# Mixture-of-experts stage: first layer in transposed form, its routed weights read from DRAM block by block

## The chip, the cores and the metric

One core of one Trainium2 chip runs the whole program. The metric is the device time of one execution in microseconds (us), the median of three runs for the kernel before.

## The reference

The program takes 6250 nodes with 256 features each. It normalises them, adds a graph attention layer over 100000 edges and a mixing layer, normalises again, and ends in a mixture of experts with one shared expert, which sees every node, and eight routed experts, of which each node takes its best two. Only that last part is touched:

```python
gelu = lambda t: jax.nn.gelu(t, approximate=False)
shared = gelu(x @ W1s + b1s) @ W2s + b2s
...
h = gelu(jnp.einsum('bsd,edf->bsef', x, W1p) + b1p)
priv = jnp.einsum('bsef,efd->bsed', h, W2p) + b2p
routed = jnp.einsum('bsed,bse->bsd', priv, mask)
return shared + routed
```

W1 takes 256 features to 1024 hidden values (1 MB in float32 for one expert), W2 takes 1024 back to 256 (1 MB).

## The kernel before

The program is a row of stages, each in a block of its own. The last two are `route` (which node goes to which expert, in which slot) and `experts`. The table of blocks that `route` leaves tells the expert of each block of 128 rows: 49 blocks of the shared expert (nodes in order) and then 105 blocks of routed slots, 154 in all.

In `experts` each engine runs its own program over the blocks, two buffers deep, and semaphores set the order. **PE** (line 1711, `body`) does, for block s: `turn(s + 2)`, two transposes of the token rows into `pX`; `first_layer(s + 1, j=0)`; `turn_hidden(s)`; `first_layer(s + 1, j=1)`; `second_layer(s)`. The first layer (L1676) holds the 128x128 turned tokens in the array and moves 512 columns of weights through it, two accumulating matmuls for each half j; its result has tokens on the partitions. So **DVE** copies each half out of PSUM to `hidden` (L1589), PE turns it in eight 128x128 transposes (L1684) into `pG`, and **ACT** reads that for the GELU with the bias (L1648) and writes `hiddenT`, which the second layer (L1692) takes in eight accumulating matmuls. DVE then adds the bias and, for a routed block, multiplies by the gate (L1594, L1604).

Where tokens come from: for shared blocks SP loads them (L1510), stores the results (L1518) and loads the residual rows (L1514). For routed blocks POOL gathers them with an indirect DMA (L1539) and adds the results to the rows of the sum with another (L1550), each add behind the landing of the one before. Ahead of that POOL scatters the slots of all choices (L1529, 98 indirect DMAs).

All weights lie in SBUF: `w_up` and `w_down` hold nine experts each. The shared expert is loaded by SP in `route` (L1356); ACT issues the loads of the eight routed experts, four DMAs each (L1326, L1327, L1329, L1330), at the start of its program in `experts` (L1653), ahead of its first GELU. The routed blocks wait for the counted landing of all of them (`all_in`).

Of the kernel before, what the change touches and what calls it, by code (L numbers as in the profile page):

```python
# [30 lines left out]
ACT = mybir.ActivationFunctionType  # L31
AX = mybir.AxisListType
ds = bass.ds
IndexOn = bass.IndirectOffsetOnAxis

P = 128
N, D = 6250, 256
E = 100000
H, HD = 8, 32
X, F = 8, 1024  # L40
DK = D // P
# [39 lines left out]
def freed(t):  # L81

    return t + 1
# [60 lines left out]
class Kernel:  # L144
# [22 lines left out]
    def sb(self, stack, name, shape, dt=F32):  # L167
        return stack.enter_context(self.nc.sbuf_tensor(self.unique(name), shape, dt))
# [1150 lines left out]
def load_weights(k, queue, experts):  # L1319

    shared = ("L0_ffn_W1s", "L0_ffn_b1s", "L0_ffn_W2s", "L0_ffn_b2s")
    routed = ("L0_ffn_W1p", "L0_ffn_b1p", "L0_ffn_W2p", "L0_ffn_b2p")
    for e in experts:
        u, c1, d, c2 = (k.ins[n] if e == X else k.ins[n][e] for n in (shared if e == X else routed))
        landed = k.shared_in if e == X else k.routed_in
        queue.dma_start(k.w_up[:, e, :, :], u.rearrange("(c p) f -> p c f", p=P)).then_inc(landed, 16)  # L1326
        queue.dma_start(k.w_down[:, e, :, :], d.rearrange("(c p) n -> p c n", p=P)).then_inc(landed, 16)  # L1327
        with k.nc.allow_non_contiguous_dma("short bias columns"):
            queue.dma_start(k.b_up[:, e, :], c1.rearrange("(c p) -> p c", p=P)).then_inc(landed, 16)  # L1329
        queue.dma_start(k.b_down[:, e, :], c2.partition_broadcast(P)).then_inc(landed, 16)  # L1330
# [118 lines left out]
def experts(k):  # L1449
# [10 lines left out]
    rows_i, rows_f = sb("slot_rows", [P, BLK, 2]), sb("slot_rows_f", [P, 2, BLK])  # L1460
    tokens, gates = sb("tokens_of_block", [P, RB], I32), sb("gates_of_block", [P, RB, 1])
    x2, yb = sb("x2_in", [P, 2, D]), sb("result_plus_bias", [P, 2, D])
    xt, hp, ht, y = (sb(n, [P, 2, w]) for n, w in (("tokensT", DK * P), ("hidden", F), ("hiddenT", FK * P), ("result", D)))
    HF = F // 2
    px, pw = k.ps(st, "pX", [P, 512]), k.ps(st, "pSlots", [P, 512])
    ph = [k.ps(st, f"pH{j}", [P, 512]) for j in range(2)]
    pg = [k.ps(st, f"pG{j}", [P, 512]) for j in range(2)]
    py = [k.ps(st, f"pY{j}", [P, 512]) for j in range(2)]
    x_in, x2_in, x_got, stored, added = ([k.sem(f"p8_{n}{b}") for b in range(2)] for n in (
        "tokens", "x2", "tokens_gathered", "stored", "added"))  # L1470
    filled, tok_in, tok_s, tok_pe, x_own, own = (k.sem("p8_" + n) for n in (
        "slots_filled", "slot_rows", "slot_columns", "slots_turned", "index", "dve"))
    tab_in, tx, xt_s, up, hp_s, th, gl, dn, y_s = (k.sem("p8_" + n) for n in (
        "table", "turned", "tokensT", "up", "hidden", "hidden_turned", "gelu", "down", "result"))

    SLOTS_AT, FIRST = NT // 2 - 6, NT // 2 - 1
    assert NT % 2 == 1 and NB % 2 == 0
# [24 lines left out]
    with nc.Block() as block:  # L1502
        @block.sync
        def _(sp):
            sp.dma_start(tabs[:, :], k.block_d).then_inc(tab_in, 16)
            prime(k, sp, stored)

            def load(t, b, rows, i):
                sp.wait_ge(tx, freed(t))
                sp.dma_start(xg[:, b, :], k.x2n_d[ds(t * P, P), :]).then_inc(x_in[b], 16)  # L1510

            def load_x2(t, b, rows, i):
                sp.wait_ge(y_s, freed(t))
                sp.dma_start(x2[:rows, b, :], k.x2_d[ds(t * P, rows), :]).then_inc(x2_in[b], 16)  # L1514

            def store(t, b, rows, i):
                sp.wait_ge(y_s, done(t))
                sp.dma_start(k.acc_d[ds(t * P, rows), :], y[:rows, b, :]).then_inc(stored[b], 16)  # L1518

            pipeline(sp, (0, load), (4, store), (2, load_x2))  # L1520

        @block.gpsimd
        def _(pool):
# [55 lines left out]
        def _(dve):  # L1579
# [2 lines left out]

                dve.tensor_copy(xt[:, b, :], px[:, 0:DK * P]).then_inc(xt_s, 1)

            def hidden(s, b):
                dve.wait_ge(th, 2 * freed(s))
                for j in range(2):
                    dve.wait_ge(up, 2 * s + j + 1)
                    dve.tensor_copy(hp[:, b, j * HF:(j + 1) * HF], ph[j][:, :]).then_inc(hp_s, 1)  # L1589

            def result(s, b, i, shared):
                e = dve.value_load(tabs[0:1, ds(s, 1)], min_val=0, max_val=X)
                dve.wait_ge(dn, done(s))
# [13 lines left out]
            def head():  # L1607
                dve.sem_inc(y_s, CREDIT)
                dve.wait_ge(sh_in, 64)
                dve.wait_ge(tab_in, 16)  # L1610
                turn(0, 0)
                turn(1, 1)
                hidden(0, 0)

            def body(s, b, i):

                shared = s < NT if isinstance(s, int) else not phase
                if not (isinstance(s, int) and s == NB - 2):
                    turn(s + 2, b)
                hidden(s + 1, 1 - b)  # L1620
                result(s, b, i, shared)

            phase = []
# [9 lines left out]

            def routed():
                phase.append("routed")
                dve.wait_ge(all_in, 64 * X)

            steps(dve, head, body, lambda: result(NB - 1, 1, NB // 2 - 1, False), slots, routed)

        @block.scalar  # L1640
        def _(act):
            def gelu(s, b):
                e = act.value_load(tabs[0:1, ds(s, 1)], min_val=0, max_val=X)  # L1643
                act.wait_ge(dn, freed(s))
                for c in range(FK):
                    if c % 4 == 0:
                        act.wait_ge(th, 2 * CREDIT + 2 * s + c // 4 + 1)
                    nc.scalar.activation(ht[:, b, c * P:(c + 1) * P], pg[c // 4][:, c % 4 * P:(c % 4 + 1) * P], ACT.Gelu,  # L1648
                                         bias=b1[:, ds(e, 1), c]).then_inc(gl, 1)

            act.sem_inc(gl, FK)
            act.wait_ge(sh_in, 64)
            load_weights(k, act, range(X))  # L1653
            act.wait_ge(tab_in, 16)
            steps(act, lambda: None, lambda s, b, i: gelu(s, b), lambda: gelu(NB - 1, 1),
                  routed=lambda: act.wait_ge(all_in, 64 * X))

        @block.tensor
        def _(pe):
# [8 lines left out]
                    last = nc.tensor.transpose(px[:, c * P:(c + 1) * P], xg[:, b, c * P:(c + 1) * P], k.ident[:, :])  # L1668
                last.then_inc(tx, 1)

            def first_layer(s, b, e, j):
                pe.wait_ge(xt_s, s + 1)
                if not (isinstance(s, int) and s == 0):
                    pe.wait_ge(hp_s, 2 * s)
                for c in range(DK):
                    last = nc.tensor.matmul(ph[j][:, :], xt[:, b, c * P:(c + 1) * P],  # L1676
                                            w1[:, ds(e, 1), c, j * HF:(j + 1) * HF], start=c == 0, stop=c == DK - 1)
                last.then_inc(up, 1)

            def turn_hidden(s, b):  # L1680
                pe.wait_ge(hp_s, 2 * s + 2)
                pe.wait_ge(gl, FK * s + FK)
                for c in range(FK):
                    last = nc.tensor.transpose(pg[c // 4][:, c % 4 * P:(c % 4 + 1) * P], hp[:, b, c * P:(c + 1) * P], k.ident[:, :])  # L1684
                    if c % 4 == 3:
                        last.then_inc(th, 1)

            def second_layer(s, b, e):
                pe.wait_ge(y_s, freed(s))
                for c in range(FK):  # L1690
                    pe.wait_ge(gl, FK * s + FK + c + 1)
                    last = nc.tensor.matmul(py[b][:, 0:D], ht[:, b, c * P:(c + 1) * P], w2[:, ds(e, 1), c, :],  # L1692
                                            start=c == 0, stop=c == FK - 1)
                last.then_inc(dn, 1)
# [4 lines left out]
            def head():  # L1699
                pe.sem_inc(tx, CREDIT)  # L1700
                pe.sem_inc(dn, CREDIT)
                pe.sem_inc(th, 2 * CREDIT)
                pe.wait_ge(sh_in, 64)
                pe.wait_ge(tab_in, 16)
                turn(0, 0, 0, True)
                turn(1, 1, 0, True)
                e = expert(0)
                first_layer(0, 0, e, 0)
                first_layer(0, 0, e, 1)

            def body(s, b, i):

                e0, e1 = expert(s), expert(s + 1)
                if not (isinstance(s, int) and s == NB - 2):
                    turn(s + 2, b, i + 1, s + 2 < NT if isinstance(s, int) else not phase)
                first_layer(s + 1, 1 - b, e1, 0)
                turn_hidden(s, b)
                first_layer(s + 1, 1 - b, e1, 1)
                second_layer(s, b, e0)

            def slots():
                pe.wait_ge(tok_s, 1)
# [5 lines left out]

            def routed():
                phase.append("routed")  # L1730
                pe.wait_ge(all_in, 64 * X)

            def tail():
                turn_hidden(NB - 1, 1)
                second_layer(NB - 1, 1, expert(NB - 1))

            steps(pe, head, body, tail, slots, routed)
# [5 lines left out]
def build(nc, ins, out):  # L1743
# [26 lines left out]
    message(k)  # L1770
    update(k)
    wide.close()
    k.w_up, k.w_down = sb("w_up", [P, X + 1, DK, F]), sb("w_down", [P, X + 1, FK, D])
    k.b_up, k.b_down = sb("b_up", [P, X + 1, FK]), sb("b_down_rows", [P, X + 1, D])
    k.shared_in, k.routed_in = k.sem("shared_weights_in"), k.sem("routed_weights_in")
    route(k)
# [28 lines left out]
```

## Time and profile before

| | us |
|---|---|
| runs shown | 3942.18, 3957.94, 3971.58 |
| median | 3957.94 |
| span of the profiled execution, first to last instruction | 3973.7 |
| granted TensorE clock, mean over that span | 0.809 of 2.4 GHz |

| engine | busy us | share of the span |
|---|---|---|
| PE (matmul) | 2850.0 | 72% |
| PEld (weight load) | 1811.5 | 46% |
| POOL | 2007.2 | 51% |
| DVE | 1894.9 | 48% |
| ACT | 707.5 | 18% |

The profiled execution has no other time than its span, which is 15.8 us above the median of the runs. PE is the matrix unit, PEld its loading of the stationary operand, DVE the vector engine, ACT the activation engine, POOL the GpSimd engine, SP the engine that here only issues DMAs; a "q" after an engine's name is its instruction queue (ACTq issuing a DMA). A float32 matmul appears as two records of PE and two of PEld, a transpose as one of each. Busy shares are means over stages with very different limits, so the argument goes by stage.

### The profile page before, as it was taken

The numbers are of one execution on the slowest core, as the hardware profiler recorded it, in microseconds if no ns is written. First come the engines' busy times: TensorE is split into PE (matmuls) and PEld (weight loads), VectorE is DVE, ScalarE is ACT, GpSimd is POOL, SyncE is SP. The second block draws the span as 40 slices with busy tenths as digits, with TensorE's granted clock in tenths as the row PEclk, the third lists the DMA queues.
The fourth block names the chain that finished last, engine by engine and source line by source line (L and its number), as shares of the span: only waits on it lengthen the run. The fifth ranks groups of instructions, "written<-read, shape, count | busy, mean of one in ns | idle before, by whom it ended". The sixth has DMA issues, their size and how long they took to land. (4 is left out here: it accounts for less than half of the span.)

```text
span 3973.7 us, 59507 instructions
## 1 busy us (share of the span) xinstructions
PE 2850.0 (72%) x11724; PEld 1811.5 (46%) x11725; DVE 1894.9 (48%) x3949; ACT 707.5 (18%) x2323; POOL 2007.2 (51%) x2164
## 2 busy tenths in 40 slices
PE   4478799930005666666666659817999999999996
PEld 3257444410003434343434336604666676666664
DVE  4369666639506555555555544522333333333331
ACT  2223122200000000000000002302332222222221
POOL 1478777765006777777777752354000333333332
PEclk8899799965556676667676655958999999999998
DMA  4200000001003333333333372364111121212123
GB/s 146 51 3 2 3 3 3 3 11 38 16 25 86 104 104 104 102 104 105 104 104 105 104 82 75 120 147 99 51 48 48 35 34 32 34 32 33 33 33 83
DMA packets 238560, 243.16 MB, mean 61 GB/s; under 512 B 126807, under 2 KB 203175, under 8 KB 237606
## 3 DMA queue, kind: packets, MB, share of 16 engines
q0 software_dynamic: 82800, 152.14, 16.8%
q1 hardware_dynamic: 135766, 72.86, 6.7%
q10 hardware_dynamic: 19968, 17.86, 2.1%
q8 instruction: 10, 0.16, 0.0%
q14 instruction: 16, 0.13, 0.0%
HBM read 195.23 MB, written 53.86 MB: 63 GB/s over the span
## 5 line engine op out<-in xcount | busy, mean ns | idle before, releaser
L1162 PE MATMUL pSum<-group_weighted,group_onehot 128*128 128x264 f32 x1760 | 754.2, 583 | 631.7 <-DVE group_weighted L1133 418.1
L1097 POOL DMA_INDIRECT group_feat<-feat_rows,group_records x880 | 883.5, 1004 | 309.7 <-issue 255.2
L1162 PEld LDWEIGHTS pSum<-group_weighted,group_onehot 128*128 128x128 f32 x1760 | 451.4, 278 | 934.2 <-issue 854.8
L1692 PE MATMUL pY<-w_down,hiddenT 128*128 x2464 | 559.1, 380 | 71.8 <-ACT hiddenT L1648 71.4
L531 POOL DMA_INDIRECT gathered_el<-el_rows,gather_index x476 | 520.0, 1092 | 159.3 <-issue 136.5
L1676 PE MATMUL pH<-w_up,tokensT 128*128 x1232 | 581.9, 595 | 0.5 <-issue 0.5
L1692 PEld LDWEIGHTS pY<-w_down,hiddenT 128*128 128x128 f32 x2464 | 467.8, 190 | 203.4 <-issue 147.3
L1648 ACT ACTIVATE hiddenT<-pG,b_up 128x128 f32<-128x128 f32 x1232 | 334.3, 383 | 771.3 <-PE pG L1684 771.1
L1550 POOL DMA_INDIRECT sum_rows<-result,sum_index x105 | 167.9, 1599 | 440.6 <-DVE result L1604 419.5
L1589 DVE COPY hidden<-pH 128x512 f32<-128x512 f32 x308 | 212.8, 691 | 361.5 <-PE pH L1676 361.5
L1133 DVE TENSOR_TENSOR group_weighted<-group_feat,group_records 128x512 f32<-128x512 f32 x440 | 303.0, 689 | 156.5 <-DMA group_feat<-feat_rows,group_records 154.8
L1108 ACT ACTIVATE group_weighted<-group_records 128x16 f32<-128x16 f32 x440 | 94.9, 216 | 1230.3 <-DMA group_records<-edge_rows 619.8
L1594 DVE TENSOR_TENSOR result_plus_bias<-pY,b_down_rows 128x256 f32<-128x256 f32 x154 | 65.3, 424 | 517.2 <-PE pY L1692 517.2
L1130 DVE TENSOR_SCALAR group_onehot<-node_numbers,group_records 128x128 f32 x880 | 223.5, 306 | 160.3 <-issue 157.4
L1143 DVE TENSOR_TENSOR node_sums<-node_sums,pSum 128x264 f32 x440 | 186.3, 423 | 198.6 <-PE pSum L1162 198.4
L1676 PEld LDWEIGHTS pH<-w_up,tokensT 128*128 128x128 f32 x1232 | 211.0, 191 | 150.1 <-issue 150.0
L1536 POOL COPY token_index<-tokens_of_block 128x1 int32 (+1 forms) x105 | 76.8, 731 | 349.4 <-PE pX L1668 349.4
L1684 PEld LDWEIGHTS pG<-ident,hidden 128*128 128x128 f32 x1232 | 144.3, 141 | 80.8 <-issue 80.7
L1684 PE MATMUL pG<-ident,hidden 128*128 128x128 f32 x1232 | 159.7, 273 | 0.0
L1539 POOL DMA_INDIRECT tokens<-x2n_rows,token_index x105 | 105.4, 1004 | 87.0 <-POOL token_index L1536 85.0
L666 DVE TENSOR_REDUCE exp_stage<-pP 128x8 f32<-128x392 f32 x162 | 91.7, 566 | 73.1 <-PE pP L813 72.9
L590 DVE TENSOR_TENSOR onehot_lo<-iota_bf,dst_lo 128x2176 bf16<-128x2176 bf16 x49 | 118.0, 2407 | 0.3 <-issue 0.3
(345 smaller groups left out, 3049.5 us busy)
## 6 DMA issues: line engine op xcount, KB each, us to landing
group_feat<-feat_rows,group_records POOLq DMA_INDIRECT x880, 2.8
w_up<-in_L_ffn_W1p ACTq DMA_DIRECT2D x8, 1024.0 KB, 11.5
w_down<-in_L_ffn_W2p ACTq DMA_DIRECT2D x8, 1024.0 KB, 14.4
gathered_el<-el_rows,gather_index POOLq DMA_INDIRECT x476, 2.3
group_records<-edge_rows SPq DMA_DIRECT2D x440, 10.0 KB, 1.8
tokens<-x2n_rows SPq DMA_DIRECT2D x49, 128.0 KB, 2.1
out<-sum_rows POOLq DMA_DIRECT2D x5, 1250.0 KB, 13.4
xn<-in_x SPq DMA_DIRECT2D x4, 1536.0 KB
```

Of the source, the lines that this page charges most:

```text
L531: pool.indirect_dma_start(got[:, b, c, :], None, k.el_d[:, :], IndexOn(ap=idx[:, b, c:c + 1], axis=0)).then_inc(g_land[b], 16)
L1097: pool.indirect_dma_start(feat[:, u, j, :], None, k.feat_d[:, :], IndexOn(ap=rec[:, u, at:at + 1].bitcast(I32), axis=0)).then_inc(feat_in[ ...
L1130: dve.tensor_scalar(oh[:, u, j, :], nodes[:, ds(tile[u] * P, P)], rec[:, u, j * R + H:j * R + H + 1], None, ALU.is_equal)
L1133: last = dve.tensor_tensor(wt[:, u, :, 0:D].rearrange("p j (h c) -> p j h c", h=H), feat[:, u, :, :].rearrange("p j (h c) -> p j h c", h=H ...
L1143: dve.tensor_tensor(k.agg[:, ds(tile[u], 1), :], k.agg[:, ds(tile[u], 1), :], ps[u][:, 0:GF].unsqueeze(1), ALU.add).then_inc(sum_done, 1)
L1162: last = nc.tensor.matmul(ps[u][:, 0:GF], oh[:, u, j, :], wt[:, u, j, :], start=j == 0, stop=j == GJ - 1)
L1550: pool.indirect_dma_start(k.acc_d[:, :], IndexOn(ap=sidx[:, b, :], axis=0), y[:, b, :], None, compute_op=ALU.add).then_inc(added[b], 16)
L1589: dve.tensor_copy(hp[:, b, j * HF:(j + 1) * HF], ph[j][:, :]).then_inc(hp_s, 1)
L1648: nc.scalar.activation(ht[:, b, c * P:(c + 1) * P], pg[c // 4][:, c % 4 * P:(c % 4 + 1) * P], ACT.Gelu, bias=b1[:, ds(e, 1), c]).then_inc( ...
L1676: last = nc.tensor.matmul(ph[j][:, :], xt[:, b, c * P:(c + 1) * P], w1[:, ds(e, 1), c, j * HF:(j + 1) * HF], start=c == 0, stop=c == DK - 1)
L1684: last = nc.tensor.transpose(pg[c // 4][:, c % 4 * P:(c % 4 + 1) * P], hp[:, b, c * P:(c + 1) * P], k.ident[:, :])
L1692: last = nc.tensor.matmul(py[b][:, 0:D], ht[:, b, c * P:(c + 1) * P], w2[:, ds(e, 1), c, :], start=c == 0, stop=c == FK - 1)
```

## The change

The first layer now holds a 128x128 piece of the weights in the array and moves the 128 turned tokens through it. For each of eight groups of 128 hidden values two matmuls accumulate over the 256 features, and the result already has hidden values on the partitions: it lands in `ph[b][j]` where ACT reads it. The DVE copy, the eight transposes and their semaphores are gone. The GELU signals after four groups, and the second layer waits for all eight of its block before its first matmul.

`w_up` in SBUF keeps the shared expert alone. For a routed block SP loads the 1 MB of its expert's W1 from DRAM into one of two buffers (`w1r`): the first two at the start of the stage, ahead of the token loads, each later one when the first layer that used the buffer two blocks earlier has ended.

```diff
@@ -1323,7 +1323,8 @@
     for e in experts:
         u, c1, d, c2 = (k.ins[n] if e == X else k.ins[n][e] for n in (shared if e == X else routed))
         landed = k.shared_in if e == X else k.routed_in
-        queue.dma_start(k.w_up[:, e, :, :], u.rearrange("(c p) f -> p c f", p=P)).then_inc(landed, 16)
+        if e == X:
+            queue.dma_start(k.w_up[:, :, :], u.rearrange("(c p) f -> p c f", p=P)).then_inc(landed, 16)
         queue.dma_start(k.w_down[:, e, :, :], d.rearrange("(c p) n -> p c n", p=P)).then_inc(landed, 16)
         with k.nc.allow_non_contiguous_dma("short bias columns"):
             queue.dma_start(k.b_up[:, e, :], c1.rearrange("(c p) -> p c", p=P)).then_inc(landed, 16)
@@ -1460,18 +1461,17 @@
     rows_i, rows_f = sb("slot_rows", [P, BLK, 2]), sb("slot_rows_f", [P, 2, BLK])
     tokens, gates = sb("tokens_of_block", [P, RB], I32), sb("gates_of_block", [P, RB, 1])
     x2, yb = sb("x2_in", [P, 2, D]), sb("result_plus_bias", [P, 2, D])
-    xt, hp, ht, y = (sb(n, [P, 2, w]) for n, w in (("tokensT", DK * P), ("hidden", F), ("hiddenT", FK * P), ("result", D)))
-    HF = F // 2
+    xt, ht, y = (sb(n, [P, 2, w]) for n, w in (("tokensT", DK * P), ("hiddenT", FK * P), ("result", D)))
+    w1r = sb("w_up_of_block", [P, 2, DK, F])
     px, pw = k.ps(st, "pX", [P, 512]), k.ps(st, "pSlots", [P, 512])
-    ph = [k.ps(st, f"pH{j}", [P, 512]) for j in range(2)]
-    pg = [k.ps(st, f"pG{j}", [P, 512]) for j in range(2)]
+    ph = [[k.ps(st, f"pH{b}_{j}", [P, 512]) for j in range(2)] for b in range(2)]
     py = [k.ps(st, f"pY{j}", [P, 512]) for j in range(2)]
...
+            def load_w1(s, b):
+                e = sp.value_load(tabs[0:1, ds(s, 1)], min_val=0, max_val=X - 1)
+                sp.dma_start(w1r[:, b:b + 1, :, :], ins["L0_ffn_W1p"][ds(e, 1), :, :].rearrange("e (c p) f -> p e c f", p=P)).then_inc(w1_in[b], 16)
+
+            sp.wait_ge(tab_in, 16)
+            load_w1(NT, 1)
+            load_w1(NT + 1, 0)
             pipeline(sp, (0, load), (4, store), (2, load_x2))
+            sp.wait_ge(up, 2 * NT + 2)
+            load_w1(NT + 2, 1)
+            with sp.Fori((NT + 3) // 2, NB // 2) as i:
+                for b in range(2):
+                    sp.wait_ge(up, 4 * i + 2 * b - 2)
+                    load_w1(2 * i + b, b)
 
...
-            def hidden(s, b):
-                dve.wait_ge(th, 2 * freed(s))
-                for j in range(2):
-                    dve.wait_ge(up, 2 * s + j + 1)
-                    dve.tensor_copy(hp[:, b, j * HF:(j + 1) * HF], ph[j][:, :]).then_inc(hp_s, 1)
 
...
-                hidden(0, 0)
...
-                hidden(s + 1, 1 - b)
...
-                dve.wait_ge(all_in, 64 * X)
+                dve.wait_ge(all_in, 48 * X)
...
                 act.wait_ge(dn, freed(s))
                 for c in range(FK):
                     if c % 4 == 0:
-                        act.wait_ge(th, 2 * CREDIT + 2 * s + c // 4 + 1)
-                    nc.scalar.activation(ht[:, b, c * P:(c + 1) * P], pg[c // 4][:, c % 4 * P:(c % 4 + 1) * P], ACT.Gelu,
-                                         bias=b1[:, ds(e, 1), c]).then_inc(gl, 1)
-
-            act.sem_inc(gl, FK)
+                        act.wait_ge(up, 2 * s + c // 4 + 1)
+                    last = nc.scalar.activation(ht[:, b, c * P:(c + 1) * P], ph[b][c // 4][:, c % 4 * P:(c % 4 + 1) * P],
+                                                ACT.Gelu, bias=b1[:, ds(e, 1), c])
+                    if c % 4 == 3:
+                        last.then_inc(gl, 1)
+
+            act.sem_inc(gl, 2 * CREDIT)
...
-                  routed=lambda: act.wait_ge(all_in, 64 * X))
+                  routed=lambda: act.wait_ge(all_in, 48 * X))
...
-            def first_layer(s, b, e, j):
+            def first_layer(s, b, i, shared):
+
                 pe.wait_ge(xt_s, s + 1)
-                if not (isinstance(s, int) and s == 0):
-                    pe.wait_ge(hp_s, 2 * s)
-                for c in range(DK):
-                    last = nc.tensor.matmul(ph[j][:, :], xt[:, b, c * P:(c + 1) * P],
-                                            w1[:, ds(e, 1), c, j * HF:(j + 1) * HF], start=c == 0, stop=c == DK - 1)
-                last.then_inc(up, 1)
-
-            def turn_hidden(s, b):
-                pe.wait_ge(hp_s, 2 * s + 2)
-                pe.wait_ge(gl, FK * s + FK)
-                for c in range(FK):
-                    last = nc.tensor.transpose(pg[c // 4][:, c % 4 * P:(c % 4 + 1) * P], hp[:, b, c * P:(c + 1) * P], k.ident[:, :])
-                    if c % 4 == 3:
-                        last.then_inc(th, 1)
+                if not shared:
+                    pe.wait_ge(w1_in[b], 16 * (i - NT // 2 + b))
+                for j in range(2):
+                    pe.wait_ge(gl, 2 * s + j + 1)
+                    for c in range(4 * j, 4 * j + 4):
+                        for q in range(DK):
+                            w = w1[:, q, c * P:(c + 1) * P] if shared else w1r[:, b, q, c * P:(c + 1) * P]
+                            last = nc.tensor.matmul(ph[b][j][:, c % 4 * P:(c % 4 + 1) * P], w, xt[:, b, q * P:(q + 1) * P],
+                                                    start=q == 0, stop=q == DK - 1)
+                    last.then_inc(up, 1)
 
             def second_layer(s, b, e):
                 pe.wait_ge(y_s, freed(s))
+                pe.wait_ge(gl, 2 * CREDIT + 2 * s + 2)
                 for c in range(FK):
-                    pe.wait_ge(gl, FK * s + FK + c + 1)
                     last = nc.tensor.matmul(py[b][:, 0:D], ht[:, b, c * P:(c + 1) * P], w2[:, ds(e, 1), c, :],
                                             start=c == 0, stop=c == FK - 1)
                 last.then_inc(dn, 1)
@@ -1699,24 +1703,19 @@
             def head():
                 pe.sem_inc(tx, CREDIT)
                 pe.sem_inc(dn, CREDIT)
-                pe.sem_inc(th, 2 * CREDIT)
                 pe.wait_ge(sh_in, 64)
                 pe.wait_ge(tab_in, 16)
                 turn(0, 0, 0, True)
                 turn(1, 1, 0, True)
-                e = expert(0)
-                first_layer(0, 0, e, 0)
-                first_layer(0, 0, e, 1)
+                first_layer(0, 0, 0, True)
 
             def body(s, b, i):
 
-                e0, e1 = expert(s), expert(s + 1)
+                e = expert(s)
                 if not (isinstance(s, int) and s == NB - 2):
                     turn(s + 2, b, i + 1, s + 2 < NT if isinstance(s, int) else not phase)
-                first_layer(s + 1, 1 - b, e1, 0)
-                turn_hidden(s, b)
-                first_layer(s + 1, 1 - b, e1, 1)
-                second_layer(s, b, e0)
+                first_layer(s + 1, 1 - b, i + b, s + 1 < NT if isinstance(s, int) else not phase)
+                second_layer(s, b, e)
 
...
             def tail():
-                turn_hidden(NB - 1, 1)
                 second_layer(NB - 1, 1, expert(NB - 1))
 
...
-    k.w_up, k.w_down = sb("w_up", [P, X + 1, DK, F]), sb("w_down", [P, X + 1, FK, D])
+    k.w_up, k.w_down = sb("w_up", [P, DK, F]), sb("w_down", [P, X + 1, FK, D])
     k.b_up, k.b_down = sb("b_up", [P, X + 1, FK]), sb("b_down_rows", [P, X + 1, D])
     k.shared_in, k.routed_in = k.sem("shared_weights_in"), k.sem("routed_weights_in")
     route(k)
```

## Rows read from the trace of the kernel before

**Rows 1.** The page: 40 slices, TensorE busy and granted clock, in tenths.
```profile
PE   4478799930005666666666659817999999999996
...
PEclk8899799965556676667676655958999999999998
```

**Rows 2.** Busy time by stage: the start of `experts`, then routed blocks.
```profile
core 0: us, PE busy (x) PEld busy (x) DVE busy (x) ACT busy (x) POOL busy (x), PEclk, DMA share, GB/s
2605.00:2710.00 105.00, 11.94 (x30) 5.27 (x30) 5.47 (x15) 1.49 (x2) 71.64 (x76) 0.55 0.84 179
...
3096.00:3900.00 804.00, 804.00 (x3426) 559.96 (x3425) 260.95 (x503) 219.27 (x808) 300.21 (x400) 1.00 0.20 33
```

**Rows 3.** TensorE in order of time, one routed block (start, duration, what).
```profile
3402.49 3.62 PE L1692 MATMUL pY<-w_down,hiddenT 128*128 x16
3405.95 0.38 PE L1668 MATMUL pX<-ident,tokens 128*128 128x128 f32 x2
3406.16 1.88 PE L1676 MATMUL pH<-w_up,tokensT 128*128 x4
3407.88 1.04 PE L1684 MATMUL pG<-ident,hidden 128*128 128x128 f32 x8
3408.76 1.88 PE L1676 MATMUL pH<-w_up,tokensT 128*128 x4
3410.48 0.81 PE L1692 MATMUL pY<-w_down,hiddenT 128*128 x3
```

**Rows 4.** First GELU and first second layer, in order of time.
```profile
2709.80 2.17 ACT L1648 ACTIVATE hiddenT<-pG,b_up 128x128 f32<-128x128 f32 x8
...
2710.30 5.32 PE L1692 MATMUL pY<-w_down,hiddenT 128*128 x16 [71.39 <-ACT hiddenT L1648]
```

**Rows 5.** ACT's queue: the first and last of its 32 weight DMAs.
```profile
2615.34 0.44 ACTq L1326 DMA_DIRECT2D w_up<-in_L_ffn_W1p  x1
...
2701.61 5.67 ACTq L1330 DMA_DIRECT2D b_down_rows<-in_L_ffn_b2p  x1
```

**Rows 6.** Line 732 in its stage, float32, 128 moving columns, then the next line.
```profile
302.33 0.97 PEld L732 LDWEIGHTS pK<-xnT,w_k 128*128 128x128 f32 x8
302.33 1.15 PE L732 MATMUL pK<-xnT,w_k 128*128 x8
...
303.21 0.25 PEld L740 LDWEIGHTS pE<-ident,expT_stage 128*128 128x128 f32 x2
303.32 0.27 PE L740 MATMUL pE<-ident,expT_stage 128*128 128x128 f32 x1
```

**Rows 7.** Busy time of the stage of line 732; columns as in Rows 2.
```profile
240.00:310.00 70.00, 60.70 (x660) 54.12 (x659) 68.56 (x62) 25.21 (x50) 57.96 (x40) 1.00 0.04 2
```

**Rows 8.** Line 1692 by operation: weight loads, ns minimum, median, maximum.
```profile
L1692 PEld LDWEIGHTS pY<-w_down,hiddenT x2464: 186/190/337, 2710.3 to 3937.2; 128*128 128x128 f32 x190
```

**Rows 9.** Busy time while the shared expert's weights load; columns as in Rows 2.
```profile
2585.00:2590.00 5.00, 0.00 (x0) 0.00 (x0) 4.73 (x9) 0.00 (x0) 0.00 (x0) 0.50 1.03 382
```

**Rows 10.** Line 1326, all nine loads of W1, issue to landing.
```profile
DMA to landing us min/median/max: 5.1/11.5/15.7
```

**Rows 11.** Line 1550, POOL's adds to the sum, issue to landing.
```profile
DMA to landing us min/median/max: 3.7/3.8/4.2
```

**Rows 12.** POOL in order of time, one routed block.
```profile
3400.22 1.60 POOL L1550 DMA_INDIRECT sum_rows<-result,sum_index  x1 [4.15 <-DVE result L1604]
...
3402.84 1.00 POOL L1539 DMA_INDIRECT tokens<-x2n_rows,token_index  x1 [0.81 <-POOL token_index L1536]
3403.84 0.20 POOL L1542 COPY sum_index<-tokens_of_block 128x1 int32 x1
```

**Rows 13.** The page's costliest groups: the copy that goes (count; busy, mean ns).
```profile
L1589 DVE COPY hidden<-pH 128x512 f32<-128x512 f32 x308 | 212.8, 691 | 361.5 <-PE pH L1676 361.5
```

**Rows 14.** TensorE in order of time, the last block.
```profile
3932.62 1.04 PE L1684 MATMUL pG<-ident,hidden 128*128 128x128 f32 x8
3934.03 3.71 PE L1692 MATMUL pY<-w_down,hiddenT 128*128 x16 [0.37 <-DVE result L1604]
```

More of the change, by code:

```diff
@@ L1462, in experts @@
     x2, yb = sb("x2_in", [P, 2, D]), sb("result_plus_bias", [P, 2, D])
-    xt, hp, ht, y = (sb(n, [P, 2, w]) for n, w in (("tokensT", DK * P), ("hidden", F), ("hiddenT", FK * P), ("result", D)))
-    HF = F // 2
+    xt, ht, y = (sb(n, [P, 2, w]) for n, w in (("tokensT", DK * P), ("hiddenT", FK * P), ("result", D)))
+    w1r = sb("w_up_of_block", [P, 2, DK, F])
     px, pw = k.ps(st, "pX", [P, 512]), k.ps(st, "pSlots", [P, 512])
-    ph = [k.ps(st, f"pH{j}", [P, 512]) for j in range(2)]
-    pg = [k.ps(st, f"pG{j}", [P, 512]) for j in range(2)]
+    ph = [[k.ps(st, f"pH{b}_{j}", [P, 512]) for j in range(2)] for b in range(2)]
     py = [k.ps(st, f"pY{j}", [P, 512]) for j in range(2)]
-    x_in, x2_in, x_got, stored, added = ([k.sem(f"p8_{n}{b}") for b in range(2)] for n in (
-        "tokens", "x2", "tokens_gathered", "stored", "added"))
+    x_in, x2_in, x_got, stored, added, w1_in = ([k.sem(f"p8_{n}{b}") for b in range(2)] for n in (
+        "tokens", "x2", "tokens_gathered", "stored", "added", "w_up_of_block"))
     filled, tok_in, tok_s, tok_pe, x_own, own = (k.sem("p8_" + n) for n in (
         "slots_filled", "slot_rows", "slot_columns", "slots_turned", "index", "dve"))
-    tab_in, tx, xt_s, up, hp_s, th, gl, dn, y_s = (k.sem("p8_" + n) for n in (
-        "table", "turned", "tokensT", "up", "hidden", "hidden_turned", "gelu", "down", "result"))
+    tab_in, tx, xt_s, up, gl, dn, y_s = (k.sem("p8_" + n) for n in (
+        "table", "turned", "tokensT", "up", "gelu", "down", "result"))
     SLOTS_AT, FIRST = NT // 2 - 6, NT // 2 - 1
@@ L1730, in routed @@
                 phase.append("routed")
-                pe.wait_ge(all_in, 64 * X)
+                pe.wait_ge(all_in, 48 * X)
             def tail():
-                turn_hidden(NB - 1, 1)
                 second_layer(NB - 1, 1, expert(NB - 1))
```

## The prediction, made before the change was run

> **What bounds the kernel now.** I read four views. The page's slices first [rows 1]: in the last dozen slices TensorE is busy nine tenths and more at a granted clock of nine tenths to full, so in this stage, unlike the earlier ones, the matrix unit itself is the likely bound. The busy time by stage says it outright [rows 2]: over 804 us of routed blocks PE is busy for 804.00 us at clock 1.00, while DVE has 261, ACT 219, POOL 300 and the DMA engines a share of 0.20. In the first 105 us of the stage it is the reverse: PE 11.94 us, DMA share 0.84. Since a pipelined PE can look busy without being at its limit, I next read one block in order of time, by starts and not by durations [rows 3]: second layer from 3402.49 to 3405.95 (3.46 us), token turn to 3406.16 (0.21), first half of the first layer to 3407.88 (1.72), eight transposes to 3408.76 (0.88), second half to 3410.48 (1.72). That is 7.99 us with no gap, and what sets it is the work of PE. The fourth view is the start of the stage: ACT issues its weight DMAs from 2615.34 to 2707.28 [rows 5], only then does its first GELU run, and PE has waited 71.39 us for it [rows 4]. So there are two places where time can come from: 154 blocks on PE (the copy has 308 calls, two for a block [rows 13]), and the wait at the start.
>
> **The work of a block.** What goes: the eight transposes, 0.88 us of PE, and the two copies, 691 ns each [rows 13], which are DVE's and lay beside PE, so they give nothing by themselves. The first layer keeps its multiplications but cuts them otherwise. Before, four matmuls move 512 columns each, eight records in 2 x 1.72 = 3.44 us, 0.43 us a record [rows 3]. After, sixteen matmuls move 128 columns each: 32 records, each with a weight load of its own, where before there were 8 loads. By columns moved alone a record costs 0.43 / 4 = 0.1075 us and the layer again 3.44 us. Whether 32 loads fit beside that is the question that decides this change. In rows 3 nothing answers it, but another stage has exactly the new form: line 732 multiplies float32, 128x128 weights held, 128 columns moved, eight records in a row, at clock 1.00 [rows 6, 7]. Its first load starts at 302.33, the next line's first load at 303.21: 0.88 us for eight load-matmul pairs, 0.110 us each. From first matmul to the next line's first matmul it is 0.99 us, 0.124 each, but that includes the first load, which a running stream hides behind the matmul ahead. I take 0.110, so 32 x 0.110 = 3.52 us, and keep 0.1075 (3.44) and 0.124 (3.96) as ends. The new block is 0.21 + 3.52 + 3.46 = 7.19 us, 0.80 less; by the ends 0.88 or 0.36 less.
>
> The GELU is not in the way. In the new order the first layer of block s is followed by the second layer of s - 1, a turn and the first layer of s + 1, together 7.19 us, before the second layer of s wants its eight pieces, which take ACT 2.17 us [rows 4]. That the second layer waits for all eight and no longer for one costs nothing but at the first block: there it starts 2.17 us after the first piece instead of 0.50, but it then runs in 3.46 us where before it took 5.32, paced by the pieces [rows 4]; the ends meet within 0.2 us.
>
> From the first second layer to that of block 152 there are 152 periods: 152 x 0.80 = 121.6 us (bounds 55 to 134). The last block gains on its own: its transposes started at 3932.62 and the second layer, after the GELU, at 3934.03 [rows 14]; that 1.41 us goes, since its GELU then lies beside the second layer before.
>
> **The streamed weights.** SP now loads 1.05 MB for each routed block. The load for block s is issued when the first layer of s - 2 ends, and is wanted after a second layer, a turn, a first layer, a second layer and a turn: 3.46 + 0.21 + 3.52 + 3.46 + 0.21 = 10.86 us later. The nine loads of this size in the trace landed after 5.1 to 15.7 us, median 11.5 [rows 10]; 5.1 is the one with an empty queue ahead, the rest stood behind other megabytes on ACT's queue. In the routed stretch SP has nothing else to issue and the DMA share is 0.20, so I take 5.1, plus some tenths for SP to read the expert from the table, and no wait. At the rate of 382 GB/s that loads of this kind reached [rows 9] each takes 2.75 us of all 16 engines, 0.38 of a period, so the share goes to about 0.6. What comes under that: POOL's adds, which land in 3.8 us, one behind the other [rows 11], and its gathers. From the issue of an add to POOL being free again it is 3.82 us [rows 12]; even if a whole weight load fell into each add, 3.8 + 2.75 = 6.6 us stays under 7.19. A stall here would be late for PE through the two result buffers. The load for block 51 alone waits behind the last shared stores on SP's queue, once, at most about 2 us, which I leave out.
>
> **The start.** ACT's queue loses its eight W1 loads; 24 DMAs stay. The queue ran 91.9 us for them [rows 5], far more than issuing takes, so it waits on the DMA engines. At the rate of rows 9 eight times 1.05 MB are 22.0 us of transfer, and the two loads that SP now puts ahead take 5.5 us back: 16.5 us gained. Bounds: if W1 was not what held the queue, nothing goes and the 2.1 MB at the stretch's mean 179 GB/s [rows 2] cost 12 us; if time goes by bytes, 1.05 of 2.2 MB per expert are 44 us. I take 16.5, by the clean rate. SP's token loads now stand behind those 2.1 MB and behind the landing of the table; that makes PE's first blocks some 7 us later, under a wait of 71 us that stays some 50 us long.
>
> **The sum.** 121.6 + 1.4 + 16.5 = 139.5 us. The profiled execution's span was 3973.7 us and it has no other time; by it the new span is 3834. Against the median of the runs shown, 3957.94, the time is 3818.4. Differences under 1% (40 us) I count as no change; the runs before spread over 29 us.
>
> **Rivals.**
>
> *The weight loads show.* A load lasts 0.190 us [rows 8], longer than a matmul of 128 columns moves. If it could not run beside a matmul, each record would cost 0.190 + 0.1075 = 0.2975 us, the layer 9.52 us, the block 13.19, and the program 3957.9 + 152 x 5.20 - 18 = 4730 us. It decides from 0.138 us a record, where the layer has eaten the transposes (0.88 / 32 more) and the start's gain. Against it: the second layer's 16 records start 0.216 us apart [rows 3], each with a 0.190 us load, which leaves no room for loading after moving 256 columns; and rows 6 pace at 0.110. The Trainium skill, "TensorE: Matmul & The Clock Gate", section "The mechanism", says that a weight load overlaps a matmul in flight only where the two use different row groups of the array; all loads here use all rows, so by that rule this rival would be the forecast. The trace disagrees, with the 0.216 and the 0.110 us just named. Chance 0.02.
>
> *The pace of line 732 with its first load in it,* 0.124 us a record: 152 x 0.36 + 18 = 73 us gained, 3885 us. It would need the stream to break at each group of eight, as at a wait for the GELU's count in the middle. Chance 0.08.
>
> *The streamed weights come late.* If a load lands after L us, two periods are L + 3.52 us. With the median 11.5 the period is 7.51, 103 routed intervals lose 0.32 each, and the time is 3851. With 15.7 [rows 10] it is 9.61, the loss 249 us and the time 4067: slower than before. It decides from 13.6 us: then the routed period is 8.54 and the 103 x 0.55 us lost there eat the 39 us of the shared blocks and the 18 of start and end. For it: indirect gathers and adds on the same engines, and the loads of rows 10. Against it: those stood in a DMA share of 0.84, these will in about 0.6. Chance 0.06 that it costs but leaves a gain, 0.03 that it makes the kernel slower.
>
> *Nothing comes of it in the blocks,* because PE's unbroken busy time hides another pace (modelled ends): then only the start counts, some 3941 us. The starts in rows 3 speak against it. Chance 0.01.
>
> **How the numbers follow.** The forecast has the remaining 0.80. Its own range is 3780 (0.1075 us a record, 44 us at the start, both rounded inward) to 3850 (0.110 with 12 us lost at the start). To hold 8 in 10 with the spread of the runs the range reaches on to the second rival: 3780 to 3885. Faster by over 1%: 0.80 + 0.08 + 0.04 of the late weights = 0.92. Within 1%: 0.02 + 0.01 = 0.03. Slower by over 1%: 0.02 + 0.03 = 0.05.
>
> **What would show it.** In the profile after: PE's line of the first layer with 32 records a block, some 0.110 us from start to start; second layers 7.19 us apart in the shared and in the routed stretch alike (a difference between the two is the streamed weights); no wait of PE for a DMA of the new weight buffer, and their landing near 5 us; DMA share about 0.6 in the routed stretch; DVE's busy time 213 us less; ACT's last weight DMA ending near 2691. Wrong would be a PE line that waits for the weight buffer, a pace of 0.124 or more, or a start where ACT's queue is no shorter.

## The result, and the profile after

The changed kernel takes 3830.86 us (median of four runs, 3818.36 to 3842.34). Over the runs of the kernel before made beside it, the ratio is 0.968 (95% interval 0.964 to 0.973). The profiled execution's span is 3840.2 us, 133.5 less than the 3973.7 of before. The forecast was 3818 us, 139.5 less, in a range of 3780 to 3885; it was counted from a median of 3957.94, and the kernel before made beside the change has 3964.76, so the gain was forecast closer than the time.

First the page after: the slices that answer to [rows 1], with those of DVE and the DMA engines.

```profile
PE   4478799960002666666666665971999999999996
...
DVE  4469666647903555555555554461111111111111
...
PEclk8899799985555766666666665685999999999998
DMA  4200000000101333333333347237211266666565
```

In the last stage PE is still nine tenths busy at the full clock, DVE has fallen to one tenth, and the DMA engines stand at six tenths once the routed blocks begin. PE is the bound as before; it only has less to do. The next two views are the stage in stretches, as in [rows 2], and one routed block of PE in order of time, as in [rows 3].

```profile
core 0: us, PE busy (x) PEld busy (x) DVE busy (x) ACT busy (x) POOL busy (x), PEclk, DMA share, GB/s
3060.00:3750.00 690.00, 690.00 (x4763) 646.33 (x4762) 117.27 (x287) 217.26 (x760) 285.81 (x380) 1.00 0.62 181
```

```profile
3303.46 3.62 PE L1696 MATMUL pY<-w_down,hiddenT 128*128 x16
3306.91 0.38 PE L1675 MATMUL pX<-ident,tokens 128*128 128x128 f32 x2
3307.13 3.74 PE L1688 MATMUL pH<-tokensT,w_up_of_block 128*128 128x128 f32 x32
3310.70 3.62 PE L1696 MATMUL pY<-w_down,hiddenT 128*128 x16
```

By starts: second layer 3.45 us, turn 0.22, first layer 3.57, together 7.24; over many routed blocks 7.247, where before it was 7.983. Blocks of the shared stretch take the same 7.25. The DMA share of 0.62 is the 0.6 that was forecast.

What else the trace shows: the first second layer, which answers to [rows 4], and the one wait of PE for a streamed load, at block 51, with the stretches before it, in it and after it.

```profile
2684.56 6.47 PE L1696 MATMUL pY<-w_down,hiddenT 128*128 x16 [37.09 <-ACT hiddenT L1653]
2690.87 0.38 PE L1675 MATMUL pX<-ident,tokens 128*128 128x128 f32 x2
...
3045.17 3.62 PE L1696 MATMUL pY<-w_down,hiddenT 128*128 x16
3048.63 0.38 PE L1675 MATMUL pX<-ident,tokens 128*128 128x128 f32 x2
3051.74 5.46 PE L1688 MATMUL pH<-tokensT,w_up_of_block 128*128 128x128 f32 x32 [2.73 <-DMA w_up_of_block<-in_L_ffn_W1p]
3057.04 1.25 PE L1696 MATMUL pY<-w_down,hiddenT 128*128 x5
```

```profile
2684.50:2690.80 6.30, 6.24 (x16) 5.07 (x17) 0.00 (x0) 1.98 (x8) 4.78 (x5) 0.55 0.04 3
...
3040.00:3048.80 8.80, 8.80 (x60) 8.08 (x58) 1.18 (x3) 2.29 (x8) 1.34 (x3) 1.00 0.42 125
3048.80:3051.70 2.90, 0.21 (x2) 0.00 (x0) 1.19 (x3) 0.00 (x0) 1.00 (x1) 1.00 0.96 357
3051.70:3057.00 5.30, 5.26 (x32) 5.26 (x33) 0.00 (x0) 1.14 (x4) 2.06 (x4) 0.68 0.39 90
```

The second layer of block 0 takes 6.3 us, at a mean clock of 0.55, after 37 us of waiting. The first layer of block 51 waits 2.73 us and then takes 5.30 us where others take 3.57, at a mean clock of 0.68: the wait is paid a second time in clock. From second layer to second layer it is 11.87 us here, 4.6 more than elsewhere. SP issued this load at 3043.97, behind its last stores of shared blocks; the first layer that freed the buffer had ended at 3037.93.

Where ACT's queue ends, the answer to [rows 5]: it runs from 2611.96 to 2679.73, 67.8 us where it was 91.9.

```profile
2611.96 0.44 ACTq L1328 DMA_DIRECT2D w_down<-in_L_ffn_W2p  x1
...
2677.06 2.67 ACTq L1331 DMA_DIRECT2D b_down_rows<-in_L_ffn_b2p  x1
```

**Where the 133.5 us went.** The stage began 3.3 us earlier than in the trace of before (2611.9 against 2615.2); the change leaves the work ahead of it as it is. From there to the second layer of block 1 it is 82.8 us instead of 104.8: 22.0 us, that is 24.2 of ACT's queue less some 2 that the first second layer now adds, 1.7 by waiting for all its GELUs and the rest by running slow. From the second layer of block 1 to the last record of the last one: 1108.1 instead of 1217.4 us, 109.3 less. The end is 1.1 us longer. 3.3 + 22.0 + 109.3 - 1.1 = 133.5.

### The profile page after: what moved, and what is told of

Its sections match the earlier page's. It is cut to its first block and busy times, and to the rows that moved or that the text cites. A ratio compares the mean times of both kernels' runs of the same rounds, so it can differ in the third digit from the quotient of the medians.

```text
span 3840.2 us, 62310 instructions
## 1 busy us (share of the span) xinstructions
PE 2736.9 (71%) x14188; PEld 2003.4 (52%) x14189; DVE 1686.1 (44%) x3641; ACT 724.0 (19%) x2323; POOL 2005.4 (52%) x2164
## 5 line engine op out<-in xcount | busy, mean ns | idle before, releaser
L1696 PEld LDWEIGHTS pY<-w_down,hiddenT 128*128 128x128 f32 x2464 | 459.0, 191 | 93.3 <-issue 37.3
L1653 ACT ACTIVATE hiddenT<-pH,b_up 128x128 f32<-128x128 f32 x1232 | 350.1, 371 | 668.0 <-PE pH L1688 667.7
L1688 PE MATMUL pH<-tokensT,w_up_of_block 128*128 128x128 f32 x3360 | 394.1, 276 | 2.7 <-DMA w_up_of_block<-in_L_ffn_W1p 2.7
L1688 PEld LDWEIGHTS pH<-tokensT,w_up_of_block 128*128 128x128 f32 x3360 | 385.2, 193 | 3.0 <-issue 3.0
L1688 PE MATMUL pH<-tokensT,w_up 128*128 128x128 f32 x1568 | 184.9, 277 | 0.0
L1688 PEld LDWEIGHTS pH<-tokensT,w_up 128*128 128x128 f32 x1568 | 180.9, 194 | 0.0
```

The source lines that it names most:

```text
L1653: last = nc.scalar.activation(ht[:, b, c * P:(c + 1) * P], ph[b][c // 4][:, c % 4 * P:(c % 4 + 1) * P], ACT.Gelu, bias=b1[:, ds(e, 1), c])
L1688: last = nc.tensor.matmul(ph[b][j][:, c % 4 * P:(c % 4 + 1) * P], w, xt[:, b, q * P:(q + 1) * P], start=q == 0, stop=q == DK - 1)
```

## Experiments

Times of whole runs carry what the stages ahead do: in these eight profiles `experts` begins between 2582.4 and 2623.6 us (the last section shows why). So the table counts from the stage's first DMA, the load of the block table.

| kernel | `experts` begins | ACT's queue, us | begin to first second layer | second layer of block 1 to last record | begin to end |
|---|---|---|---|---|---|
| before | 2615.2 | 91.9 | 95.1 | 1217.4 | 1358.5 |
| changed | 2611.9 | 67.8 | 72.7 | 1108.1 | 1228.3 |
| no_stream | 2623.6 | 100.2 | 105.2 | 1103.5 | 1256.1 |
| stream_only | 2582.4 | 73.1 | 76.2 | 1222.1 | 1345.4 |
| halves | 2592.8 | 73.6 | 78.5 | 1643.3 | 1771.4 |
| later_loads | 2590.2 | 65.2 | 70.0 | 1103.5 | 1220.9 |
| spread | 2599.9 | spread | 15.4 | 1108.9 | 1169.1 |
| twice | 2586.3 | 78.8 | 83.7 | 1127.6 | 1258.3 |

**The new form alone (no_stream).** The streaming goes as a whole; of the edit only these lines are shown.

```diff
-        if e == X:
-            queue.dma_start(k.w_up[:, :, :], ...
+        queue.dma_start(k.w_up[:, e, :, :], ...
-   w = w1[:, q, c * P:(c + 1) * P] if shared else w1r[:, b, q, c * P:(c + 1) * P]
+   w = w1[:, X, q, c * P:(c + 1) * P]
```

> The new first layer without the streaming: all nine W1 stay resident and are loaded by ACT as before, and the first layer of every block takes the shared expert's W1 from a fixed address (so routed blocks use the wrong expert's weights; all else is unchanged). Theory (the blocks gain because eight transposes leave PE's stream and 32 records take as long as 8 did): 7.24 us from second layer to second layer in the shared and the routed stretch, ACT's queue as long as before (92 us), so about 152 x 0.74 + 1.4 - 2.8 = 111 us under the kernel before, some 3854 us. Rival (part of the block's gain, or its missing 0.05 us to the forecast 7.19, belongs to the streaming or to the traffic it makes): a routed period other than 7.24, below it if the traffic slows the weight loads.

Measured: 3867.45 us, ratio 0.973 (0.965 to 0.981), within the stage 102.4 us less than before. One routed block:

```profile
3407.75 3.62 PE L1679 MATMUL pY<-w_down,hiddenT 128*128 x16
3411.21 0.38 PE L1660 MATMUL pX<-ident,tokens 128*128 128x128 f32 x2
3411.43 3.74 PE L1671 MATMUL pH<-tokensT,w_up 128*128 128x128 f32 x32
3415.00 1.25 PE L1679 MATMUL pY<-w_down,hiddenT 128*128 x5
```

7.25 us, with a DMA share of 0.22 instead of 0.62. So all of the blocks' gain is the new form's, and the streaming traffic neither adds to the 7.25 nor is to blame that it isn't 7.19. The 13 us by which the median misses 3854 lie inside the spread of its own four runs, 3836 to 3892. The profiled one took 3881.84: in it `experts` begins 8.4 us later than in the trace of before, and the same 32 DMAs hold ACT's queue for 100.2 us, not 92.

**The streaming alone (stream_only).** The loads and waits of the change come in as well; shown is the operand.

```diff
-   w1[:, ds(e, 1), c, j * HF:(j + 1) * HF]
+   w1[:, c, j * HF:(j + 1) * HF] if shared else w1r[:, b, c, j * HF:(j + 1) * HF]
```

> The old first layer (tokens held, 512 columns of weights moved, copy and transposes kept), but W1 of a routed block streamed as in the change. Theory (streaming pays only at the start, by the shorter ACT queue, and is hidden afterwards): block period 7.99 us as before, ACT's queue about 68 us instead of 92, one stall of up to 4 us at the first block whose load is issued late, so 20 us under the kernel before, some 3944 us. Rival (the streamed loads cost something in every routed block): a routed period above 7.99 us, and a time near or above that of the kernel before.

Measured: 3929.83 us, ratio 0.990 (0.985 to 0.994). Within the stage 13.1 us are gained, where some 20 were expected: 18.8 at ACT's queue, and 4.7 lost between block 1 and the end. The rest of what the whole runs gain lies ahead of the stage, which the edit leaves as it is: in this trace `experts` begins 32.8 us earlier. Its routed blocks:

```profile
3404.71 3.62 PE L1709 MATMUL pY<-w_down,hiddenT 128*128 x16
3408.17 0.38 PE L1683 MATMUL pX<-ident,tokens 128*128 128x128 f32 x2
3408.39 1.88 PE L1693 MATMUL pH<-w_up_of_block,tokensT 128*128 128x512 f32 x4
3410.10 1.04 PE L1701 MATMUL pG<-ident,hidden 128*128 128x128 f32 x8
3410.98 1.88 PE L1693 MATMUL pH<-w_up_of_block,tokensT 128*128 128x512 f32 x4
3412.70 1.67 PE L1709 MATMUL pY<-w_down,hiddenT 128*128 x7
```

3404.71 to 3412.70 is the old 7.99. The streamed weights cost a block nothing here either; 3.8 us of the loss are block 51, 11.79 us long, with one wait of 1.9 us for the first late load and the slow records behind it.

**Who paces a record (halves).**

```diff
+   for h in range(0, P, P // 2):
...
-   matmul(ph[b][j][:, c % 4 * P:(c % 4 + 1) * P], w, xt[:, b, q * P:(q + 1) * P], ...)
+   matmul(ph[b][j][:, c % 4 * P + h:... + P // 2], w, xt[:, b, q * P + h:... + P // 2], ...)
```

> The changed kernel with each first-layer matmul cut into two of 64 columns: the same columns, twice the weight loads (64 records instead of 32 per block). Theory (at 128 columns the weight load already paces the record, at about 0.107 to 0.112 us, and moving fewer columns cannot hurry it): first layer about 7.0 us, period about 10.7 us, time about 3831 + 152 x 3.4 = 4350 us. Rival (the 128 columns pace the record and loads have room to spare): 64 records at about 0.056 us, period and time unchanged, about 3831 us.

Measured: 4366.34 us in one run. In order of time:

```profile
3404.17 0.38 PE L1675 MATMUL pX<-ident,tokens 128*128 128x128 f32 x2
3404.39 7.26 PE L1689 MATMUL pH<-tokensT,w_up_of_block 128*128 128x64 f32 x64
3411.48 0.87 PE L1697 MATMUL pY<-w_down,hiddenT 128*128 x3
```

64 records in 7.09 us, 0.111 us each, though each moves only 64 columns; the period is 10.82 us over many blocks. So the columns don't set that pace. A rival is left that this run can't tell from the load, a fixed time for issuing any record with its load; the trace of before excludes it, in the stage of line 732 [rows 6, 7], where the clock is 1.00 and every bf16 record of line 755 has a 128x128 load of its own:

```profile
305.34 0.59 PEld L755 LDWEIGHTS pHist<-onehot_hi,onehot_lo 128*128 128x128 bf16 x17
305.45 0.60 PE L755 MATMUL pHist<-onehot_hi,onehot_lo 128*128 128x49 bf16 x17
305.89 1.14 PE L732 MATMUL pK<-xnT,w_k 128*128 x8
```

17 records start in 0.44 us, 0.026 each. A record with its load can be issued that fast, so the 0.11 belong to float32 and not to the issue; with the columns out too, the float32 load is what the traces leave. With 128 columns the matmul, 0.1075 by its columns, happens to need about as long. The two kernels together also split the layer: 7.09 - 3.57 = 3.52 us for 32 more records is 0.110 each, the pace of line 732 [rows 6]. What is left of the 3.57, some 0.05 us, is there once in a layer.

**Earlier and later loads (later_loads).**

```diff
-            load_w1(NT, 1)
-            load_w1(NT + 1, 0)
-            pipeline(sp, (0, load), (4, store), (2, load_x2))
-            sp.wait_ge(up, 2 * NT + 2)
-            load_w1(NT + 2, 1)
+            ...                                  # the steps of the pipeline up to NT - 2
+            load_w1(NT, 1)
+            load_w1(NT + 1, 0)
+            for s in range(NT - 1, NT + 4):
+                if s == NT + 3:
+                    sp.wait_ge(up, 2 * NT + 2)
+                    load_w1(NT + 2, 1)
+                step(s, s % 2, s // 2)
```

> The changed kernel with the first three streamed loads moved on SP's queue: those of blocks 49 and 50 from the start of the stage to the last shared steps, and that of block 51 ahead of the store of the last shared block but not behind it. Theory (they hold up the start and cause the one stall): no wait of PE for the buffer at block 51, about 4.6 us, and an ACT queue shorter by the 5.5 us that 2.1 MB take at 382 GB/s: about 10 us less, some 3821 us. Rival (the 2.1 MB at the start cost nothing, since something other than the bytes holds ACT's queue): ACT's queue stays at about 68 us, and only the 4.6 us go.

Measured: 3807.05 us, ratio 0.959 (0.954 to 0.963). PE waits for no streamed load any more, and from block 1 to the end it is 1103.5 instead of 1108.1 us: the 4.6 us are confirmed, and 1103.5 is also what no_stream takes, without any streaming. In the stage the kernel gains 7.4 us over the changed one; the rest of the 23.8 between the medians lies ahead of the stage, which begins 21.7 us earlier in this trace. ACT's queue is 65.2 us; the three kernels with the two early loads have 67.8, 73.1 and 73.6, so the theory's 5.5 us lies inside their own spread, and the rival is not excluded by this run. In twice, with two more loads at the start, the queue is 78.8 us. Zero, two and four loads then give 65.2, 71.5 (mean) and 78.8, some 3.4 us for each. That points to the theory, but with one trace each at the ends, and the same DMAs held the queue for 91.9 us in before and 100.2 in no_stream, so it is not shown.

**Weight DMAs among the first blocks (spread).** On top of later_loads:

```diff
-            load_weights(k, act, range(X))
...
+            for s in range(2 * X):
+                gelu(s, s % 2)
+                if s % 2:
+                    load_weights(k, act, (s // 2,))
```

> As the kernel with the later streamed loads, and ACT issues the weights of one routed expert after every second of its first 16 GELUs, not all of them ahead of the first. Theory (PE waits at the start for nothing but ACT's queue, which is not needed so early): the first second layer starts near 2645 us instead of 2684.6, as soon as tokens, two first layers and the GELU allow, so about 40 us less than the changed kernel on top of the stall at block 51, some 3786 us. Rival (the weight DMAs hold ACT up wherever they are issued, or take the engines from the token loads): PE waits for the GELU or for tokens in the first 16 blocks, and most of the 40 us come back there.

Measured: 3765.76 us, ratio 0.950 (0.946 to 0.955), the best of all. Its start:

```profile
2606.66 5.07 PE L1715 MATMUL pH<-tokensT,w_up 128*128 128x128 f32 x32
2611.57 0.38 PE L1702 MATMUL pX<-ident,tokens 128*128 128x128 f32 x2
2611.79 3.74 PE L1715 MATMUL pH<-tokensT,w_up 128*128 128x128 f32 x32
2615.36 3.62 PE L1723 MATMUL pY<-w_down,hiddenT 128*128 x16
2618.82 0.38 PE L1702 MATMUL pX<-ident,tokens 128*128 128x128 f32 x2
```

PE does not wait for a GELU at all. The first second layer starts 15.4 us after the stage begins instead of 72.7, and runs in 3.46 us, at a clock of 1.00. Of the rival a little is true: ACT is held up to 7.9 us by its own DMAs, PE waits 4.3 us for tokens in the first blocks, and block 1 to the end is 5.4 us longer than in later_loads. The gain in the stage is 51.8 us over later_loads. At the start it is 57.3 us over the changed kernel, where 40 were expected: those were counted from the token loads of the changed kernel, which stood behind two streamed loads (first turn of tokens 21.5 us after the stage began, here 4.7).

**Twice the traffic (twice).**

```diff
+   sp.dma_start(w1x[:, b:b + 1, :, :], ins["L0_ffn_W1p"][ds(e, 1), :, :]...).then_inc(w1_in[b], 16)
-   pe.wait_ge(w1_in[b], 16 * (i - NT // 2 + b))
+   pe.wait_ge(w1_in[b], 32 * (i - NT // 2 + b))
```

> The changed kernel with every streamed W1 read twice, the second copy into a buffer of its own that nobody reads; PE waits for both. Theory (loads are far inside their window of 10.9 us, landing near 5 us; only the time of the 16 DMA engines can bind, share 0.62 + 0.38 = 1.0): routed period between 7.25 and 7.7 us, time 3831 to 3877 us. Rival (loads now land only just inside the window): landing grows by the second megabyte to some 16 us, the routed period to (16 + 3.57) / 2 = 9.8 us, the time to about 4095 us.

Measured: 3847.37 us, ratio 0.971 (0.966 to 0.976).

```profile
3060.00:3700.00 640.00, 632.65 (x4312) 586.34 (x4311) 105.78 (x258) 196.90 (x692) 257.22 (x342) 1.00 0.94 318
```

```profile
PE pH L1690 <- DMA w_up_again<-in_L_ffn_W1p: 11.5, 14, 5.3
```

With a DMA share of 0.94, 318 GB/s, PE waits 14 times, 11.5 us in all, and from block 1 to the end loses 19.5 us against the changed kernel. The longest wait, 5.3 us, is that of block 51 again; 13 waits, 6.2 us in all, are left for the 102 loads after it. The time is inside the theory's range, and the 9.8 us period of the rival did not come. How early the loads land is not in the trace; that they are seldom late until the engines' time is nearly used up is.

## Why the prediction was right, and where not

- *PE's work bounds the blocks; the copies on DVE give nothing by themselves.* Right: DVE lost 209 us of busy time on the page (1894.9 to 1686.1) and the blocks gained what PE's starts show.
- *32 records at 0.110 us.* Right in the pace, which another stage had shown in the same form. The term was mis-sized by 0.05 us a layer: 3.57 and not 3.52. With the rounding of the other terms the blocks gain 0.736 us each and not 0.80; times 152 that is 9.7 us, the largest miss in the sum.
- *The weight loads run beside the matmuls.* Right. The Trainium skill's rule in "TensorE: Matmul & The Clock Gate", section "The mechanism", that a load overlaps a matmul only in another row group, would have made 0.2975 us of the record; halves and the changed kernel both show 0.11 with all rows in use. The same section of the Trainium skill also lets a load go ahead of a matmul into a background weight buffer, and with that the 0.11 agree. The rival that followed from the row groups is gone.
- *The streamed loads stay inside 10.86 us.* Right for all blocks but one: the periods are the same with them and without them (7.25 in the changed kernel and in no_stream, 7.99 in stream_only and before), and beyond block 51 loads were late only in twice, at a share of 0.94. The trace gives a landing for one load only, that of block 51: 7.53 us on the chain of waits, not the 5.1 that was taken, with the DMA engines at 0.96.
- *Block 51: about 2 us, left out.* Its place was right, the wait behind the last shared stores; wrong in size: 4.6. The wait was 2.7, and most of the rest is the clock, 0.68 over the 5.3 us after it.
- *The GELU at the first block costs nothing, because the 5.32 us before were paced by its pieces.* Wrong. After the change the same 16 records ran behind all their GELUs and took 6.3 us, and in spread, without the long wait, 3.46. What slowed them before was mostly the clock after 71 us of idling: it was 0.69 over those 5.3 us, and 3.46 / 0.69 is 5.0.
- *The start gains 16.5 us.* Under-sized: ACT's queue ran 24.2 us shorter in this pair and ended at 2679.7, not near 2691; 22.0 of that reached the second layer of block 1. By all profiles the queue takes 91.9 and 100.2 us with the eight W1 loads and 65.2 with neither them nor the early streamed ones: 3.9 us a load where the clean rate gave 2.75. That rate, 382 GB/s, had been read where nothing else moved; while ACT's queue ran before, the DMA engines stood at a share of 0.94 (2616 to 2707 us) and moved only 198 GB/s. POOL's scatter and the short rows of the other loads shared them then; which of the two made the difference no run separates. The token loads, forecast 7 us later, came 12.7 later (first turn 21.5 us after the stage began, before 8.8), and the wait left was 37 us, not some 50; neither costs time while ACT's queue ends last.
- *POOL's adds hold.* Right where it matters: they land after 3.9 us in the median and 6.8 at most (before 3.8 and 4.2 [rows 11]), POOL waits for them 86 us in all, and PE for none. Only the end is 1.1 us later: the last two second layers now start 3.46 us apart and not 4.86, the 1.4 us that were forecast for the last block, so the last add waits 2.8 us for the landing of the one before it.

The misses point both ways (blocks 9.7 short, block 51 4.6 short, end 1.1 short, start 5.5 over), which is why the sum is closer than its terms: 139.5 against 133.5, of which 130.2 in the stage. That they cancel, and that 3.3 us more came from ahead of the stage, is luck.

## What to carry to other kernels

Where a result has to be transposed after a matmul, compute it in the transposed form: the columns moved are the same, and the transposes, the copy and the wait between them go. Look for the new form's shape elsewhere in the trace and take its pace from there, because here a float32 record of 128 columns took no longer than one of 64. Weights for such a form may be streamed as long as the DMA engines keep spare time (here a share of 0.62), but the first loads of a stream need their place in the queue chosen by hand (4.6 us here); and DMAs that an engine issues ahead of its first real work can be spread among the work (51.8 us here).

## What the runs showed of the hardware

A float32 record with 128x128 weights loaded for it takes 0.11 us from start to start at the 2.4 GHz level whether it moves 128 columns or 64 (3.57 us for 32, 7.09 for 64). A bf16 record with a load of the same 128x128 and 49 columns takes 0.026 (0.44 us for 17).

After a wait of 2.73 us the granted clock fell: 1.00 before it, a mean of 0.68 over the 5.3 us after. In stream_only a wait of 1.89 us was followed by 0.61 over 4.4 us. The two stalls cost their blocks 4.6 and 3.8 us, 1.7 and 2.0 times the wait.

The stage `update`, which no kernel here changes, makes the traces differ most ahead of `experts`: its bias matmuls (line 1297) span 148.0 to 182.5 us in the eight. From one tile's bias matmul to the next tile's it takes 5.18 us early in the stage, at the 1.2 GHz level (0.50 over 2412 to 2418 us), and 3.07 us late in it, at the 2.4 GHz level (1.00 over 2562 to 2566), in the trace of before:

```profile
2412.39 1.22 PE L1297 MATMUL pU<-update_bias,ones 1*128 1x256 f32 x2
...
2417.57 1.22 PE L1297 MATMUL pU<-update_bias,ones 1*128 1x256 f32 x2
...
2562.25 0.69 PE L1297 MATMUL pU<-update_bias,ones 1*128 1x256 f32 x2
...
2565.32 0.69 PE L1297 MATMUL pU<-update_bias,ones 1*128 1x256 f32 x2
```

How much of the stage runs at the higher level differs from trace to trace: the mean over 2390 to 2580 us is 0.77 in the trace of before, where `experts` begins at 2615.2, and 0.89 in that of stream_only, where it begins at 2582.4. Why the clock rises earlier in some traces is open. So a few microseconds in `experts` are read from its own beginning here.
